# Reordering the engines' work inside layer 0's turns of a two-layer transformer kernel

**Profile.** The page is one execution under the profiler, slowest core; times in us unless marked ns, Lnnn a source line. Parts: engine busy times, 40 slices in busy tenths (PEclk is TensorE's granted clock), DMA queues, the critical chain, the costliest instruction groups (busy, mean ns, idle before and its releaser), DMA issues. The chain is left out here.

```text
span 1088.4 us, 21153 instructions
## 1 busy us (share of the span) xinstructions
PE 917.6 (84%) x6577; PEld 732.8 (67%) x6577; DVE 699.9 (64%) x2192; ACT 454.8 (42%) x1120; POOL 452.7 (42%) x479
## 2 busy tenths in 40 slices
PE   1779979899889899899898969687889999999950
PEld 0435756657557567567666658686789999999950
DVE  0682746757828748648557456488677777777737
ACT  0224324263343443343433524255456555555530
POOL 0133014151352543443343344553237776667750
PEclk9877979999989889799899889699899999999985
DMA  9882752807400100101011011752457778777767
GB/s 363 309 268 80 236 171 88 267 13 235 139 34 17 45 33 28 33 34 33 29 36 38 24 35 56 277 177 98 142 145 123 137 134 136 134 132 128 126 110 258
DMA packets 73049, 133.33 MB, mean 123 GB/s; under 512 B 8144, under 2 KB 63312, under 8 KB 71520
## 3 DMA queue, kind: packets, MB, share of 16 engines
q1 hardware_dynamic: 42528, 50.69, 15.3%
q0 software_dynamic: 20736, 28.85, 15.2%
q10 hardware_dynamic: 9680, 52.45, 14.3%
HBM read 96.27 MB, written 77.64 MB: 160 GB/s over the span
## 5 line engine op out<-in xcount | busy, mean ns | idle before, releaser
L774 POOL DMA_INDIRECT ffn_sums<-tile_y,tile_index x112 | 174.9, 1561 | 107.7 <-DMA ffn_sums<-tile_y,tile_index 44.8
L2025 PE MATMUL psum<-moe_weights,hT_ffn_high 128*128 (+1 forms) x576 | 134.3, 357 | 9.8 <-DVE hT_ffn_low L1564 9.8
L1256 DVE TENSOR_REDUCE minus_max<-psum 128x2 f32<-128x512 f32 (+1 forms) x192 | 119.1, 683 | 27.3 <-PE psum L1866 18.0
L663 POOL TENSOR_TENSOR hid_low<-hid,hid_high 128x256 fp32r<-128x256 f32 x64 | 47.0, 735 | 184.2 <-ACT hid_high L827 184.2
L692 POOL DMA_INDIRECT expert_rows<-token_rows,places x96 | 100.8, 1050 | 49.2 <-DVE places L1443 24.9
L2025 PE MATMUL psum<-moe_weights,hid_high 88*128 (+1 forms) x576 | 105.2, 306 | 0.0
L2025 PEld LDWEIGHTS psum<-moe_weights,hT_ffn_high 128*128 128x128 f32 x576 | 93.3, 194 | 16.1 <-issue 7.7
L1327 DVE COPY ctx_raw<-psum 128x256 f32<-128x256 f32 x64 | 27.1, 424 | 117.2 <-PE psum L1921 117.2
L998 ACT ACTIVATE hid<-psum 128x176 f32<-128x176 f32 x144 | 45.7, 317 | 92.0 <-PE psum L2025 87.1
L1366 DVE SCALAR_TENSOR_TENSOR hid<-hid,psum 128x176 f32<-128x176 f32 x144 | 48.4, 336 | 48.4 <-ACT hid L998 48.3
L2025 PEld LDWEIGHTS psum<-moe_weights,hid_high 88*128 88x128 f32 x576 | 78.8, 194 | 0.5 <-issue 0.5
(11 more groups left out here) (269 smaller groups left out, 2273.4 us busy)
## 6 DMA issues: line engine op xcount, KB each, us to landing
expert_rows<-in_padrows ACTq DMA_DIRECT2D x8, 4608.0 KB, 24.9
tile_rows<-expert_rows SPq DMA_DIRECT2D x112, 144.0 KB
acc_rows<-ffn_sums SPq DMA_DIRECT2D x24, 256.0 KB, 6.0
ffn_sums<-in_padrows ACTq DMA_DIRECT2D x2, 2048.0 KB, 35.6
moe_raw<-in_moe ACTq DMA_DIRECT2D x3, 1216.0 KB, 7.0
moe_raw<-in_moe ACTq DMA_DIRECT2D x2, 1824.0 KB, 7.4
setup_area<-in_wmod SPq DMA_DIRECT2D x2, 1536.0 KB, 12.5
moe_raw<-in_moe ACTq DMA_DIRECT2D x1, 2432.0 KB, 25.8
```

What stands on the lines that cost most here:

```text
L663: po.tensor_tensor(HL[i][:, :], HB[i][:, :], HH[i][:, :].bitcast(F32), ALU.subtract)\
L774: po.indirect_dma_start(acc[i % SUMS][:, :], bass.IndirectOffsetOnAxis(ap=IX[:, i:i + 1], axis=0), YS[:, i % 4, :], None, compute_op=ALU.a ...
L1256: dve.tensor_reduce(to, B_MAX[gg].rearrange("p (r t) -> p r t", r=REP if u == 0 else 2), AX.X, ALU.max, negate=True).then_inc(s["max_done" ...
L2025: ins = mm(out, x(k, xs_), w(k, ws), start=(first and n == 0), stop=(last and n == 5), skip_group_check=True)
```

**Old kernel.**

| | before |
|---|---|
| median of 3 runs | 1094.36 us (1089.26 to 1100.48) |
| profiled execution, its time | 1090.15 us |
| profiled execution, its span | 1088.4 us |
| PE busy over the span | 917.6 us (84%) |
| PEld | 732.8 us (67%) |
| DVE | 699.9 us (64%) |
| ACT | 454.8 us (42%) |
| POOL | 452.7 us (42%) |
| mean granted TensorE clock, share of full | 0.904 |
| PE busy in 100 to 610 us of the span | 458.45 of 510 us |

**Computes.**

```python
x = L0_attn_x                                        # (8, 256, 256)
# layer 0
h = layernorm(x) * (1 + ca) + sa
x = x + ga * attention0(h)      # 32 query heads of 8, 8 key heads, rotary, causal
h = layernorm(x) * (1 + cb) + sb
x = x + gb * (fwht(silu(h @ W1.T) * (h @ W3.T)) @ W2.T)      # 1024 hidden
# layer 1, with its own sa, ca, ga, sb, cb, gb
h = layernorm(x) * (1 + ca) + sa
x = x + ga * attention1(h)      # 16 query heads over one key and one value head
h = layernorm(x) * (1 + cb) + sb
scores = softmax(h @ gate_w.T)                       # 16 experts
topk_w, topk_ids = top_k(scores, 6)
topk_w = topk_w / (topk_w.sum(-1) + 1e-20)
x = x + gb * (sum_e combine[:, e] * swiglu(h, w13[e], w2[e]) + swiglu(h, sw13, sw2))
```

**Modification.** The list of each engine inside `turn0` is reordered; no arithmetic is added or left out.

- TensorE: the product `gu0(jf, 0)` stands behind the first scores and the third query stack instead of ahead of the first scores.
- ScalarE: the evictions of the query stack stand ahead of `high_qk(b, 1)` and ahead of the first `tanh`; `modulate2` of `c2` stands ahead of `high(2)` and `tanh(3)`.
- VectorE: the tiles of the score phase stand ahead of layer 1's mean and norm; the second half of `residual0(prev)` moves from the end of the score phase into its step 4; the mean of `c1` stands ahead of tile 4 and its norm ahead of `place`; `route2` is divided, and its second half, `row_weights`, runs behind `place`.
- GpSimd: the norm of `c1` moves from step 1 to the end of step 0 of the context phase; the three sends of `c2` move from steps 4, 5 and 7 behind all masks.
- The lists behind layer 0 (FIN_DVE, SH_DVE) run `row_weights` right behind `route2`.

```diff
@@ tables
-        PE0_MAX = {0: [("gu", 1)], 1: [("gu", 2)], 2: [("gu", 3), ("down", 0)], 3: [("down", 1)], 5: [("gu", 4)]}
+        PE0_MAX = {0: [("gu", 0), ("gu", 1)], 1: [("gu", 2)], 2: [("gu", 3), ("down", 0)], 3: [("down", 1)], 5: [("gu", 4)]}
@@ gpsimd, turn0
                         causal(g - 1, 1, 2 * g + 1)
                         causal(g, 1, 2 * g + 1)
-                        if g == 1 and c1 is not None:
-                            norm(1, "attn", c1)
                         causal(g, 0, 2 * g + 2)
+                    if g == 0 and c1 is not None:
+                        norm(1, "attn", c1)
                     if g in POOL0_CTX:
                         tile(POOL0_CTX[g])
                     if g == 2 and nxt is not None:
                         norm(0, "attn", nxt)
-                    if g in (4, 5, 7) and c2 is not None:
-                        send(c2, {4: 0, 5: 1, 7: 2}[g])
+                if c2 is not None:
+                    for k in range(3):
+                        send(c2, k)
                 tile(7)
@@ scalar, turn0
-                high_qk(b, 1)
                 evac_qst(0)
                 evac_qst(1)
+                high_qk(b, 1)
...
+                evac_qst(2)
                 tanh(0)
-                evac_qst(2)
                 tanh(1)
                 high(0)
                 evac_qst(3)
                 tanh(2)
                 high(1)
+                part("modulate2", c2)
                 high(2)
                 tanh(3)
-                part("modulate2", c2)
@@ vector, turn0
+                    if n == 2:
+                        split_maxima(0)
+                    if n in DVE0:
+                        tile(DVE0[n])
                     if n == 0:
                         part("mean2", c2)
                     if n == 1:
                         part("norm2", c2)
-                    if n == 2:
-                        split_maxima(0)
                     if n == 4:
                         part("max2", c2)
+                        if prev is not None:
+                            residual0(prev, 1)
                     if n == 5:
                         split_maxima(1)
-                    if n in DVE0:
-                        tile(DVE0[n])
...
                 part("route", c2)
+                part("mean", c1)
                 tile(4)
                 part("route2", c2)
-                if prev is not None:
-                    residual0(prev, 1)
-                part("mean", c1)
...
                     if g == 0:
+                        part("norm", c1)
                         part("place", c2)
-                        part("norm", c1)
+                        part("row_weights", c2)
@@ vector, routing
                 dve.tensor_tensor(CNT[:, b + 1, :], CNT[:, b, :], SC[:, :], ALU.add).then_inc(s["selected"], 1)
+
+            def row_weights(b, st):
+
+
                 st(dve, dve.tensor_tensor(CW[:, :, :], S18[:, :, 0:EXP], SEL[:, :, :], ALU.mult))
                 st(dve, dve.tensor_reduce(WS[:, :], CW[:, :, :], AX.X, ALU.add))
@@ tensor, turn0
                 q_stack(0)
                 q_stack(1)
-                if jf is not None:
-                    gu0(jf, 0)
```

More of the change, by code:

```diff
@@ L476, in adaln_two_layers @@
         FIN_DVE = {0: [("mean2", B5), ("mean", A7)], 2: [("norm2", B5)], 3: [("norm", A7)], 8: [("max2", B5)], 10: [("max", A7)],
-                   11: [("route", B5)], 12: [("softmax", A7)], 14: [("route2", B5)], 18: [("wo", A7), ("wo_add", A7)],
+                   11: [("route", B5)], 12: [("softmax", A7)], 14: [("route2", B5), ("row_weights", B5)], 18: [("wo", A7), ("wo_add", A7)],
                    19: [("place", B5)], 20: [("mean2", A7)]}
@@ L484, in adaln_two_layers @@
         SH_DVE = {-2: [("mean", B7), ("norm2", B6)], -1: [("norm", B7)], 1: [("max2", B6)], 3: [("route", B6)],
-                  4: [("max", B7), ("route2", B6)], 5: [("softmax", B7)], 6: [("place", B6)], 10: [("wo", B7), ("wo_add", B7), ("mean2", B7)],
-                  11: [("norm2", B7)], 13: [("max2", B7)], 14: [("route", B7)], 15: [("route2", B7)], 17: [("place", B7), ("tables", B7)], 18: [("tables2", B7)],
+                  4: [("max", B7), ("route2", B6), ("row_weights", B6)], 5: [("softmax", B7)], 6: [("place", B6)], 10: [("wo", B7), ("wo_add", B7), ("mean2", B7)],
+                  11: [("norm2", B7)], 13: [("max2", B7)], 14: [("route", B7)], 15: [("route2", B7), ("row_weights", B7)], 17: [("place", B7), ("tables", B7)], 18: [("tables2", B7)],
                   19: [("from_start", B7)], 21: [("past_end", B7)], 23: [("onehot", B7)]}
@@ L1529, in chain @@
                     route2(b, order)
+                if what == "row_weights":
+                    row_weights(b, order)
                 if what == "place":
```

**Estimate beforehand.** The prediction took TensorE to bind in layer 0's turns. Gains of 26, 14 and about 7 us less 4 us summed to 43 us; two thirds, 28 us, were taken, giving 1066 us, range 1042 to 1090.

**After the run.** New time over old: 0.9516, so faster.

The kernel took 1044.28 us (median of 4 runs, 1040.35 to 1047.91) against 1095.55 us for the kernel before beside it: a ratio of 0.9516, with a 95% interval of 0.9481 to 0.9551. The medians are 51.3 us apart, and the ratio is a gain of 4.8%. The profiled executions have spans of 1046.2 and 1088.4 us, 42.2 us apart; this one of before was near its fastest and this one of after its slowest. A slower execution of one kernel mostly shows a lower granted clock: the kernel before took 1090.85 us with a mean clock of 0.904 and 1101.89 with 0.892.

What follows compares the result with a forecast made beforehand.

Steps and rivals of the forecast that it cites:

- the wait for layer 1's normalised rows: TensorE's 2.4 us wait in six layer 0 turns goes, with 2.0 us of lower clock behind it: 26 us.
- the wait for the last masks: TensorE's 2.4 us wait for causal masks in four turns goes, with 1.2 us of lower clock: 14 us.
- the small waits for the feed-forward product's hidden tiles (`hid`) and for layer 1's transposed rows (`hT`): In layer 0's turns, most of hid's 4.1 and hT's 3.2 us of TensorE waits goes: about 7 us.
- a new wait ahead of the first scores: First scores wait some 0.6 us more in seven turns, query stack evictions no longer being covered: 4 us lost.
- a third of the sum of 43 us: Waits partly turn up elsewhere, VectorE being nearly full in the score phase; two thirds are kept, 28 us.
- The way to a slower kernel: Clock falls before first scores (seven turns x 3 us), removed waits move to VectorE and ScalarE: about 1112 us; over 1% slower: 0.05.

**Why the prediction was right, and where its sum was short.**

The main cause of the 51 us (1095.55 to 1044.28, ratio 0.9516): TensorE, which sets the pace in layer 0, no longer stands idle for 2.4 us twice a turn, and its clock no longer falls to 1.2 GHz behind each of these waits (a low stretch, below, is a stretch at 1.2 GHz in the trace's record of the granted clock). In the four middle of layer 0's eight turns, which took 313.84 us before and 275.94 after, 37.9 less, both shares were measured. The long waits that went are 4 x (2.4 + 2.4) = 19.2 us. The clock's share is what the kernel before gained when its waits kept their length and TensorE worked through ten throw-away products in each: 16.6 us in these turns. Together that is 35.8 us. The last 2 us or so may be the score phase's new order: without it, with both waits shortened, these turns took 278.58 us, 2.6 more than after the whole change. From the last turn on the program took 8.8 us less; its two long waits (2.4 and 3.0 us) went too, but for 0.7 us, and the mean granted clock rose from 0.87 to 0.97. The first three turns took 4.9 us more.

That the clock is a cost of its own, brought on by the idle engine, was shown by that same kernel as a whole: with the throw-away products (90 in all, in nine of these waits; the last turn's second one stayed empty) and no wait shortened it took 1072.39 us beside 1097.3, 24.9 us less. In its middle turns the time at 1.2 GHz fell from 58.0 to 23.9 us (20.5 after the whole change). The Trainium skill, "TensorE: Matmul & The Clock Gate", section "HAM oscillation — how this bites in real kernels", describes such a loss of clock behind waits, and puts the price at half the time spent throttled. By that rule the 34.1 us less would be worth 17.0 us, an estimate, and the trace agrees with 16.6. It doesn't agree everywhere: at the end of the score phase, where TensorE also waits for VectorE, a low stretch of 6.8 us in place of 3.4 made a turn about 1 us longer (69.5 against 68.5 us after the change), not 1.7.

Point by point:

- That the wait for layer 1's normalised rows would go, and the clock's fall behind it, for 26 us in six turns: right. The wait is no longer among TensorE's. With this chain shortened alone the kernel took 1073.56 us, 23.7 less. Two errors in its sizes nearly cancel. The low stretch behind the wait was taken as four whole microseconds (2.0 us lost); with its neighbours at 0.81 and 0.84 it was 6.8 us long, 3.4 us lost at half speed. And five waits were long, not six.
- That the wait for the last masks would go with the transfers behind all masks, for 14 us in four turns: right. With this alone the kernel took 1081.42 us, 15.9 less; the wait fell from 9.9 us in all to 0.8 between 100 and 560 us. Five turns had it, not four: the last turn's wait of 3.0 us, which ended at 632.6 us, went to 0.7.
- That the small waits for the feed-forward product's hidden tiles (`hid`) and for layer 1's transposed rows (`hT`) would go, for 7 us, against 4 us for a new wait ahead of the first scores: the first half came true, and the new wait appeared, but it was mis-sized: 1.9 us once and 1.1 in each later turn, 8.4 us over seven turns, where the prediction had 0.6 a turn. The score phase reordered by itself took 1096.32 us, ratio 0.9994 (0.996 to 1.0027): nothing. In company with the other two it brought 2.6 us in the middle turns of one profiled execution each.
- That a third of the sum of 43 us would turn up elsewhere, as VectorE is nearly full in the score phase: this is the step that failed. 28 us were forecast where 51 came, and the time lies only 2 us inside the lower end of the range of 1042 to 1090. Little turned up elsewhere: TensorE's waits for the maxima of the scores went from 11.1 to 13.6 us, and beside the new wait no other grew by as much. The two long waits lay behind the score phase, where VectorE wasn't full (in the 4 us behind the first of them it was busy for 0.42), and the same 2111 products ran through with VectorE as busy as before over the middle turns (203.45 us, and 201.96 before).
- What the sum lacked altogether: low stretches of the clock depend on one another. Alone, the two edits gave 13.4 and 15.0 us in the middle turns, together 35.3. With only the first wait gone, the low stretch behind the second grew from 3.4 to 6.8 us in three of the four turns; with only the second gone, the one at the end of the score phase was 6.8 us long in all four, where before it was so in one. With the first wait gone and the second filled by throw-away products, the middle turns went from 298.81 to 287.62 us. That is 11.2 us, less than the 13.6 that a low stretch of 6.8 us a turn would cost at half speed. Why the stretches grow isn't shown, and over whole kernels (15.9 and 23.7 us alone, 44.6 together) the surplus is within the noise.

The way to a slower kernel that the prediction named, a fall of the clock behind the new wait ahead of the first scores, with the two removed waits moved to other engines, didn't come about: the clock there is 1.00 in spite of the wait of 1.1 us in the sixth turn. (Its time of 1112 us doesn't follow from its terms: seven turns x 3 us on top of 1094.36 are 1115.) The first three turns did take 4.9 us more in the profile of after, but that isn't the new wait's doing: the kernel with the score phase as before and the other two edits took 209.2 us there, as many as after (209.1). What it is stays open.

**What to carry to other kernels.**

Where TensorE sets the pace, price a wait by its length and by the low stretch of the granted clock behind it, all its slices, not the one that reads 0.50. At half speed the two waits of 2.4 us would cost 5.8 and 4.1 us each here, an estimate from the low stretches of 6.8 and 3.4 us behind them; measured, a middle turn took 8.8 us less with both waits gone and nothing else moved (78.5 to 69.6 us). Try waits out together too: with one gone the next may lose more clock than before, and a trial of each alone can undersell the pair (in these turns 13.4 and 15.0 us alone, 35.3 together). To see whether the clock is at stake at all, fill the wait with throw-away products before you look for a way to shorten it: it costs a few lines, and here it won 24.9 us by itself.

**What the runs showed of the hardware.**

- An idle of 2.4 us, with TensorE busy on both sides, was followed by a low stretch of 3.4 or 6.8 us behind each of the eight such waits of the middle turns of before; with throw-away products in the same waits there was none behind them. In the sixth turn the stretch behind the first wait began at 455.4 us, the wait had ended at 454.9: it hit work that was ready.
- The same wait of 2.4 us for the masks had a low stretch of 3.4 us behind it in the kernel before, and of 6.8 us in three of four turns of the one with the shorter chain. The 6.8 us cost about 2.5 us there, by the turns with the wait filled.
- Waits ahead of the first scores of 1.1 us didn't lower the clock in the middle turns. At the end of the score phase, where TensorE had many small waits for the maxima (busy 2.90 of 4 us, longest wait 0.3 us), it did fall, for 3.4 or 6.8 us. That stretch is in the middle turns of every kernel measured, after the change too (0.87, 0.50, 0.78). That the small waits bring it isn't shown; to fill them wasn't tried.
- The clock differs where the instructions are the same: in the first three turns, which the move of the transfers doesn't touch, the profile of that kernel has 76.1 us at 1.2 GHz and 213.1 us in all, the profile of before 47.8 and 204.3. A difference of some microseconds in those turns says nothing on an edit.
- The two halves of a norm on VectorE took 1.30 us while GpSimd ran masks beside them, and 0.73 us for the same form (layer 0's ahead of its feed-forward part, two of 128x256) when it didn't.
